# Moving the transpose pieces of the LayerNorm tail to the end of the attention step

## The edit

A piece is planned as the last thing of a step, behind the products with v of step `g - 1`, the evacuations of finished heads and the LayerNorm statistics, and no longer between the copy of the probabilities and the products with v. A piece can thereby be planned in the step that makes its `x1tmp`, where before it came in the middle of the next step. The alternating number that was handed to the pieces, and that they did not use, is gone.

```diff
         if g >= 1:
             st_evpt(g - 1)
-            if pend_tmpiece:
-                pend_tmpiece.pop(0)((g + 1) % 2)
             st_av(g - 1)
...
         while pend_tailmm and pend_tailmm[0] in x1ap_v:
             pend_tmpiece += gen_tail_mm_pieces(pend_tailmm.pop(0))
+        if pend_tmpiece:
+            pend_tmpiece.pop(0)()
     st_evpt(NST - 1)
     st_av(NST - 1)
...
-    fb = (NST - 1) % 2
...
     while pend_tmpiece:
-        pend_tmpiece.pop(0)(fb)
-        fb ^= 1
+        pend_tmpiece.pop(0)()
```

## What the kernel has to compute

```python
def layer(x):                                  # x: (2, 8192, 1024) float32
    qkv = x @ w_qkv                            # 16 heads of 64, windows of 128 queries
    # every window sees its own 128 keys and those of both neighbours (384)
    attn = softmax(q * 64**-0.5 @ k_ctx.T)     # masked at the ends of a sequence
    x = layernorm(x + attn @ v_ctx)
    w = top2_weights(softmax(x @ Wg + bg))     # 8 experts
    y = sum(w[e] * (gelu(x @ W1[e] + b1[e]) @ W2[e] + b2[e]) for e in range(8))
    return layernorm(x + y)
```

## Where the time went without the edit

| | before |
|---|---|
| time, median of 2 runs | 4576.18 us (4574.12 to 4578.24) |
| the profiled execution | 4574.56 us, span 4573.0 us |
| TensorE / VectorE / ScalarE busy, whole span | 90% / 25% / 20% |
| the same in 500 to 600 us (attention) | 55.49 / 62.78 / 45.80 us of 100 |
| granted TensorE clock in 500 to 600 us | 0.50 (1.2 of 2.4 GHz) |
| casts `x1T<-ps_tm`, L572 and L588 | 16 and 16, 29.8 and 30.7 us of VectorE idle before them |

### One profiled run, no edit

One profiled execution on the slowest core, in us unless ns is written; L12 is line 12 of the kernel. 1 busy time (PEld: TensorE's weight loads), 2 busy tenths in 40 slices (PEclk: granted clock), 3 DMA queues, 4 the chain that ended last, 5 costly groups with the idle time before them and its releaser, 6 DMA issues.

```text
span 4573.0 us, 48634 instructions; the slowest of 8 cores (4559.4 to 4573.0 us)
## 1 busy us (share of the span) xinstructions
PE 4107.6 (90%) x19776; PEld 1915.9 (42%) x19776; DVE 1142.6 (25%) x1978; ACT 903.4 (20%) x1415; POOL 76.6 (2%) x92
## 2 busy tenths in 40 slices
PE   5865555469999999999999999999999999999995
PEld 3333333324444444444444444444444444444442
DVE  1016666531111111111111111111111111111126
ACT  1224444211111111111111111111111111111111
POOL 0000000000000000000000000000000000000000
PEclk9885555579999999999999999999999999999997
DMA  6652000011222222222222222222222222222221
GB/s 113 101 89 44 19 19 15 5 19 28 42 41 37 37 37 37 37 37 37 37 37 37 39 42 42 43 38 37 37 37 37 37 37 37 37 37 37 42 33 74
DMA packets 97483, 187.26 MB, mean 41 GB/s; under 512 B 3426, under 2 KB 24290, under 8 KB 97258
## 3 DMA queue, kind: packets, MB, share of 16 engines
q0 software_dynamic: 89616, 157.36, 23.5%
q1 hardware_dynamic: 7650, 26.81, 1.7%
HBM read 333.12 MB, written 8.39 MB: 75 GB/s over the span
## 4 chain that ended last, share of the span: by engine, by line
PE 86%; DVE 6%; issue 3%; DMA 2%; ACT 1%; DVEq 1%; ACTq 0%; POOLq 0%; SPq 0%
PE ps_y L151 39%; PE ps_h L151 39%; PE ps_qk L151 4%; PE ps_sc L151 2%; PE ps_pt L151 2%; DMA W1g<-wqkv 2%; DVE stats L401 1%; ACT probs_u L409 1%; DVEq L157 1%; DVE attn_sb L479 1%; DMA W2g<-wqkv 0%; DVE xpre L494 0%; DVE y_acc L788 0%; DVE stats L469 0%; DVE outb L856 0%
## 5 line engine op out<-in xcount | busy, mean ns | idle before, releaser
L151 PE MATMUL ps_h<-x1T,W1g 128*128 128x512 bf16 x8192 | 1777.6, 380 | 36.2 <-ACT hpr L889 36.2
L151 PE MATMUL ps_y<-W2g,hpr 128*128 128x512 bf16 x8192 | 1783.3, 380 | 0.4 <-DVE y_acc L788 0.4
L914 DVE SCALAR_TENSOR_TENSOR y_acc<-ps_y,wgt,y_acc 128x1024 f32<-128x1024 f32 x512 | 657.2, 1284 | 2811.3 <-PE ps_y L151 2810.7
L151 PEld LDWEIGHTS ps_h<-x1T,W1g 128*128 128x128 bf16 x8192 | 802.4, 98 | 1005.9 <-issue 42.3
L151 PEld LDWEIGHTS ps_y<-W2g,hpr 128*128 128x128 bf16 x8192 | 803.3, 98 | 971.8 <-issue 12.6
L889 ACT ACTIVATE hpr<-ps_h,b1T 128x1024 bf16<-128x1024 f32 x512 | 571.3, 1116 | 2944.2 <-PE ps_h L151 2944.1
L151 PE MATMUL ps_sc<-k_b,q_b 64*128 64x384 bf16 x256 | 122.7, 480 | 244.2 <-ACT probs_u L409 242.0
L409 ACT ACTIVATE probs_u<-ps_sc,stats 128x384 bf16<-128x384 f32 x256 | 149.8, 585 | 248.1 <-DVE stats L469 241.7
L151 PE MATMUL ps_qk<-xT_S,W1g 128*128 128x512 bf16 (+3 forms) x640 | 140.9, 390 | 46.0 <-DMA W1g<-wqkv 39.1
L151 PEld LDWEIGHTS ps_sc<-k_b,q_b 64*128 64x128 bf16 x256 | 25.6, 100 | 275.4 <-issue 269.4
L401 DVE TENSOR_REDUCE stats<-ps_sc 128x1 f32<-128x384 f32 x256 | 139.0, 546 | 4.5 <-issue 1.0
(11 more groups left out here) (89 smaller groups left out, 670.2 us busy)
## 6 DMA issues: line engine op xcount, KB each, us to landing
W1g<-w POOLq DMA_DIRECT2D x32, 2048.0 KB, 18.3
W2g<-w POOLq DMA_DIRECT2D x32, 2048.0 KB, 17.2
W1g<-wqkv POOLq DMA_DIRECT2D x20, 1024.0 KB, 10.7
xch_q<-xh SPq DMA_DIRECT2D x18, 512.0 KB
xch<-xh SPq DMA_DIRECT2D x16, 512.0 KB
out<-outb SPq DMA_DIRECT2D x16, 512.0 KB, 2.6
W2g<-wqkv POOLq DMA_DIRECT2D x1, 2048.0 KB, 21.1
mask_s<-maskl SPq DMA_DIRECT2D x1, 192.0 KB
```

The costliest lines, as they stand in the source:

```text
L151: lambda t: t.matmul(_d, _l, _r, start=_s, stop=_e))(dst, lhsT, rhs, start, stop)
L914: ev = DV((lambda _tq, _pp, _e: lambda v: v.scalar_tensor_tensor(out=y_acc[:, _tq, :], in0=ps_y[_pp][:], scalar=wgt[:, _tq, _e:_e + 1], in ...
```

## On the chip

Run time stayed within half a per cent, down by 0.33%.

The changed kernel is faster by 0.33%: the ratio of its times to those of the kernel before is 0.9967, 95% interval 0.9953 to 0.9981. On 4576 us this is 15 us (4576 x 0.0033), between 9 and 22, which gives 4561 us, between 4554 and 4567. The profiled execution took 4557.98 us (span 4556.4 us), against 4574.56 us (span 4573.0 us) before. Some executions on this chip are disturbed on one die, whatever the kernel, so the comparisons here leave them out and stretches within the attention are read on an undisturbed die.

A forecast was written before the change was run, and what follows sets the result against it. Attention steps were taken as bound by a loop through maximum, exponential, scores and back, with no engine full. Saving 0.4 and losing 0.1 us a window gave about 4 us, raised to 6: 4576 to 4570 us, range 4560 to 4584.

The forecast's parts named there:

- What a piece costs: Attention loop: a step with a piece takes 3.51 us, without 1.61; about 1.9 us a piece, 53 us for 28.
- The first piece: Planned right behind its own x1tmp, it takes some 1.5 us of VectorE in place of 1.9 us, saving 0.4 us a window.
- the exponential ahead of it runs on meanwhile: Reason why the first piece may save somewhat more; raised the forecast saving from about 4 to 6 us.
- The second piece: VectorE also waits for the products with v, 0.36 us, less about 0.25 us of statistics: a loss of 0.1 us a window.
- the same saving in every window: Attention loop: each window saves 0.3 us, so 14 windows save about 4 us.
- The way to the other side: First piece's x1tmp wait not overlapped, second pays products in full: 0.4 us more a piece, 11 us, 4587 us; no separate chance.
- The sum: 0.3 us a window, about 4 us over 14 windows, raised to 6 us; experts untouched.
- within 2%: Whole kernel: chance 0.98 that the time changes by no more than 2%, 0.01 each for faster or slower.

## Review

### Why the prediction was right in its range and direction, and short in its size

**The main cause.** The gain is the earlier first piece of each window. The transposes of a window's first half are now planned in the step that makes the normalised window, when TensorE has finished that step's scores, transposes and products. The cast then starts 0.83 us after the normalised window is made and not 3.07 us. Before, they stood one step later, behind the exponential, scores and transposes of that step, and VectorE, which works in planned order, could not start the next row maximum until the cast was through. With every piece put back by one step, still at the end of a step, the kernel was as fast as before (ratio 0.9999, interval 0.9985 to 1.0014). With the first pieces early and only the second ones put back where they were, the attention was still 10.3 of the 12.7 us shorter (510.9 us, before 521.2, after 508.5). With the second pieces in the loop left out, first pieces cost 1.34 us each in the new place and 2.13 us in the old, 11.0 us for 14 windows.

**What a piece costs.** The prediction priced a piece at 1.9 us, from a step of 3.51 us with one and 1.61 us without, and the 28 in the loop at 53 us. With no piece in the loop the attention took 463.4 us and not 521.2 us: 57.8 us, 2.06 us a piece. The price was 8% low. What it left out is a step of another kind. The windows are taken two at a time, as a pair; in the first window of a pair three small LayerNorm statistics stand behind the first piece's cast and ahead of the next maximum.

The timeline of the kernel before:

```profile
411.64 0.69 DVE L572 CAST x1T<-ps_tm 128x512 bf16<-128x512 f32 x1 [1.83 <-PE ps_tm L151]
412.25 0.14 DVE L522 TENSOR_SCALAR stats<-stats 128x1 f32<-128x1 f32 x1
...
412.83 0.55 DVE L401 TENSOR_REDUCE stats<-ps_sc 128x1 f32<-128x384 f32 x1
```

That step takes 4.13 us between exponentials and not 3.51 us. It comes once in a pair, so by estimate it adds 4.3 us (7 x 0.62), most of what the forecast of 53 us missed.

**The first piece: the term that was mis-sized.** The prediction put 1.5 us of VectorE in place of 1.9 us, a saving of 0.4 us. It measured 1.34 in place of 2.13 us, a saving of 0.79 us. The cause was right, and both ends were off. The old price came from a step without the statistics. It fits neither window of a pair: in the middle of the attention a first piece cost 2.57 us in the first window and 1.58 us in the second, and in the new place 1.33 and 1.35 us. By estimate 0.62 us of the 2.57 us are the statistics. The new price was taken as VectorE's time alone, which the trace after shows as 1.45 us. The prediction allowed for more ("the exponential ahead of it runs on meanwhile") and added 2 us for it in all. It needed 5.5 us (14 x 0.39).

**The second piece: the wrong sign.** It was to pay the products with v, 0.36 us, less 0.25 us of statistics that fall into the wait: a loss of 0.1 us. It gained 0.12 us (2.00 to 1.88 us, by difference). The products cost only 0.16 us: in the second window of a pair a step of 3.51 us became 3.67 us. The statistics come only in the first window, and they follow a cast as long as that piece is planned ahead of the products: the first piece's cast in the kernel before, the second piece's where only the first piece is early. That step took 4.13 us in both. Now it is the second piece's step and takes 3.67 us, 0.46 us less with the products paid. In the trace after, the statistics stand ahead of the cast, which still has to wait:

```profile
469.84 0.22 DVE L525 SCALAR_TENSOR_TENSOR stats<-stats 128x1 f32<-128x1 f32 x1
470.09 0.47 PE L151 MATMUL ps_sc<-k_b,q_b 64*128 64x384 bf16 x1 [2.17 <-ACT probs_u L409]
470.13 0.15 DVE L528 TENSOR_SCALAR stats<-stats 128x1 f32<-128x1 f32 x1
...
471.69 0.69 DVE L588 CAST x1T<-ps_tm 128x512 bf16<-128x512 f32 x1 [1.40 <-PE ps_tm L151]
472.30 0.55 DVE L401 TENSOR_REDUCE stats<-ps_sc 128x1 f32<-128x384 f32 x1
```

The time from one pair of windows to the next, 32 steps, was 64.40 us with the second piece alone put back ahead of the products and 64.08 us after the change. That is these two effects for one pair, 0.46 - 0.16 = 0.30 us. So of the prediction's two sizes, the 0.36 us of the products was more than twice too large; the statistics, 4.13 - 3.51 = 0.62 us in one window of two, were near its 0.25 us a window.

**The two windows of a pair.** The prediction reckoned with the same saving in every window. Nearly the whole gain lies in the first window of each pair: the three steps of a cycle that hold its `x1tmp` and both pieces took 11.44 us before and 9.68 us after, and the six steps that follow, with those of the second window, 13.12 and 13.17 us (exponentials on core 4, mean of six cycles). With the second pieces put back, the two stretches took 10.14 and 13.02 us: the earlier first piece gains 1.30 us in the first window and 0.11 us in the second. Why it gains so little in the second window, although its cast waits as briefly there (0.84 us), no run shows.

**The way to the other side.** Each piece was to cost 0.4 us more if the wait for the normalised window was overlapped with nothing and the second piece paid the products in full. TensorE does idle for the window (19.8 us in all, 6.8 us before), but the casts come sooner all the same: VectorE waits 19 us less before them, and the products cost 0.16 us.

**The sum.** 0.3 us a window forecast, 0.9 us measured (12.7 / 14). So 6 us forecast became 12.7 us in the trace and 15 us in the times (9 to 22). The difference between the last two lies within the interval, and the experts took 3557.9 and 3557.3 us. That the time stayed inside the stated range of 4560 to 4584 us was in part luck: the ratio gives 4561 us, and its interval reaches down to 4554. That it would stay within 2% was safe: even the whole price of the 28 pieces, 57.8 us, is 1.3% of the time.

**The mechanism, tested directly.** If a piece's price is VectorE's wait behind TensorE's queue, and not the work, removing the wait and keeping all the work must remove the price. With the transposes at the end of a step and the cast behind the next step's maximum, the kernel took 0.9901 of the time before (0.9872 to 0.9929), and a piece cost 0.34 us in place of 2.06 us. VectorE's idle time before the casts fell from 60.3 us to 4.4 us. So nearly all of a piece's price came from where its two halves stood in the queues. The run changes two things at once, the transposes done in time and the cast behind the maximum instead of ahead of it, and does not price them apart. The Trainium skill, PSUM — Partial Sum Buffer, section Engine vs sequencer instructions, says that VectorE's queue is strictly first in, first out and that matmuls complete in program order. The traces agree: the maximum at 472.30 us above follows the cast that was planned ahead of it, although even the newest scores had been finished at 470.56 us. TensorE's transposes of a second piece came ahead of the products with v before the change (489.87 and 490.30 us) and behind them after it (480.12 and 479.95 us), as planned.

### What to carry to other kernels

When one engine's queue holds an instruction that needs another's result, price it by what stands ahead of the producer in the producer's own queue, not by the two durations. Plan the producer where its queue is empty and the consumer one stage later, so that the consumer hardly waits; here that took the price of a piece from 2.06 to 0.34 us. When a move changes both the place in a step and the step itself, undo each by itself: here most of the gain was in the second, which the diff's move of one line hardly shows. And when undoing one changes nothing, look at the single steps: here the new order alone made three steps in a pair 0.16 us longer and one 0.46 us shorter, which summed to nothing.

### What was not expected of the hardware

A piece taken apart cost 0.34 us, less than the 0.69 us of its cast alone. VectorE was busy for 63% of the time in this stage before, and the trace shows the cast beside the exponential; that this idle time took in about half of the cast is the likely reading, and no run tests it.

Three more matmuls ahead of a cast lengthened the step by 0.16 us, less than half of the 0.36 us that the row of these three shows. The rows of successive groups overlap: 479.95 + 0.36 = 480.31 us, while the next group starts at 480.12 us, 0.17 us behind the start of the three. The granted clock of TensorE was 0.50 (1.2 GHz) in 500 to 600 us in both kernels, so it has no part in the difference.
